# Identity products on TensorE at the phase boundaries of an FFN, attention, FFN kernel

### What does this kernel compute?

```python
x = x + 0.5 * ffn(layernorm(x))      # first FFN phase
x = x + attention(layernorm(x))      # attention phase
x = x + 0.5 * ffn(layernorm(x))      # last FFN phase, the same weights

def ffn(x):                          # x: (8, 512, 256)
    gf = global_net(x.mean(axis=1, keepdims=True), ...)
    out = x
    for _ in range(3):               # NUM_CYCLES
        h = gelu(out @ cn_w1 + cn_b1)        # 256 -> 256
        h = gelu(h @ cn_w2 + cn_b2)          # 256 -> 128
        h = gelu(h @ cn_w3 + cn_b3)          # 128 -> 64
        tf = sigmoid(h @ cn_w4 + cn_b4)      # 64 -> 1
        coupling = 0.1 + adaptive_range * (0.7 * gf + 0.3 * tf - 0.5) * 2.0
        out = out + coupling * twist(out)
    return out

def attention(x):                    # 16 heads of 64, 4 memory keys and values per head
    q, k, v = heads(x @ Wq), heads(x @ Wk), heads(x @ Wv)
    k, v = concat(mem_k, k), concat(mem_v, v)
    dots = einsum('bhid,bhjd->bhij', l2norm(q), l2norm(k)) * 10.0
    dots = einsum('hg,bgij->bhij', W_pre_th, dots)       # heads mixed, then causal mask
    dots = where(dots < 64th largest of its row, -max, dots)
    attn = einsum('hg,bgij->bhij', W_post_th, softmax(dots))
    out = merge(einsum('bhij,bhjd->bhid', attn, v) * head_scale)
    return (out * sigmoid(x @ Wg + bg)) @ Wo
```

### What does the change do?

A helper issues f32 matmuls of the identity with the identity, read four times over as 512 columns, into a PSUM bank whose contents are not read afterwards. It is called at the start and the end of both FFN phases and in the opening of the attention phase. Nothing waits for these matmuls, but TensorE takes its instructions in order. The calls issue 7 and 5 of them in the opening of the first FFN phase (9 and 5 in that of the last), 4 ahead of each of the last three turns back of either FFN phase, 8 at the end of the first FFN phase, and 6, 8, 5 and 4 in the attention opening.

```diff
+def keep_busy(nc, W, bank, times):
+
+    for _ in range(times):
+        nc.tensor.matmul(bank[:, 0:512], W.ident[:, :], W.ident[:, :].unsqueeze(1).to_broadcast([P, 4, P]), start=True, stop=True)
+
...
             if setup:
                 pe.wait_ge(setup.ident_made, 2)
+            keep_busy(nc, W, bank3, 7 if setup else 9)
             turn_in(0)
+            keep_busy(nc, W, bank3, 5)
             turn_in(1)
...
             for b in range(STEPS - NU + 2, B):
+                keep_busy(nc, W, bank3, 4)
                 turn_back(b)
             if setup:
                 pe.wait_ge(h2_ready, NU)
                 setup.turn_memory(pe, bank2)
+                keep_busy(nc, W, bank3, 8)
...
+            keep_busy(nc, W, bankM, 6)
             xT(0)
             tokens(0, "q", Wq)
             tokens(0, "k", Wk)
+            keep_busy(nc, W, bankM, 8)
             turn_qk(0, 0, "qT")
+            keep_busy(nc, W, bankM, 5)
             turn_qk(0, 1, "kT")
             for q in range(4):
                 score(0, q)
+            keep_busy(nc, W, bankM, 4)
             for n0 in range(0, NG + LAG, 2):
```

### What did one profiled run look like?

How to read it: one execution, slowest core, us unless ns; L and a number is a source line. 1 busy time by engine, 2 the same in 40 slices (tenths; PEclk the granted TensorE clock), 3 DMA queues, 4 the chain that set the end, 5 groups by cost and what they waited for, 6 DMA issues and landing times. The chain is left out here.

```text
span 2096.9 us, 56133 instructions
## 1 busy us (share of the span) xinstructions
PE 1952.4 (93%) x16059; PEld 1292.3 (62%) x16060; DVE 1668.8 (80%) x7716; ACT 1612.7 (77%) x4412; POOL 862.8 (41%) x2675
## 2 busy tenths in 40 slices
PE   7996789999999999999999999999999999996997
PEld 3433456676667666766676677666766776674433
DVE  6355389978997899789978997999699969985335
ACT  4553489978997899789968996899689978963554
POOL 3000454455445544554454445544554455421000
PEclk9997899999999999999999999999999999998998
DMA  5002012301230222122211221122112211213002
GB/s 170 26 1 95 12 33 53 79 18 45 61 73 18 62 55 60 26 54 68 45 33 48 68 48 29 48 68 48 29 48 68 48 26 46 66 45 95 0 1 80
DMA packets 113228, 104.78 MB, mean 50 GB/s; under 512 B 34449, under 2 KB 110865, under 8 KB 112913
## 3 DMA queue, kind: packets, MB, share of 16 engines
q1 hardware_dynamic: 108000, 96.65, 18.6%
q10 hardware_dynamic: 4912, 4.46, 0.7%
HBM read 19.14 MB, written 12.71 MB: 15 GB/s over the span
## 5 line engine op out<-in xcount | busy, mean ns | idle before, releaser
L1076 PEld LDWEIGHTS bankC<-R,E 128*128 128x128 f32 x2560 | 319.9, 192 | 49.7 <-issue 17.6
L1060 PE MATMUL bankB<-raw,mixpre 128*128 128x76 f32 (+37 forms) x1024 | 334.5, 421 | 13.6 <-DMA raw<-SC 12.3
L1076 PE MATMUL bankC<-R,E 128*128 128x128 f32 x2560 | 333.9, 277 | 11.5 <-POOL R L1452 11.5
L1557 DVE TENSOR_SCALAR_CACHE_REDUCE S<-S,minus_thr 128x68 f32<-128x68 f32 (+56 forms) x456 | 232.9, 511 | 110.9 <-POOL minus_thr L1436 110.1
L1427 POOL TENSOR_TENSOR S<-S,diagmask 128x8 f32<-128x8 f32 x512 | 120.2, 238 | 395.4 <-ACT S L1284 360.4
L1284 ACT ACTIVATE S<-bankB,aim_first 128x68 f32<-128x68 f32 (+56 forms) x456 | 227.3, 506 | 57.8 <-PE bankB L1060 56.9
L1452 POOL TENSOR_SCALAR R<-mixpost,rinv 128x128 f32<-128x128 f32 x512 | 199.3, 402 | 101.1 <-DVE rinv L1591 99.0
L1310 ACT ACTIVATE E<-S,nmax 128x12 f32<-128x12 f32 (+56 forms) x512 | 238.8, 523 | 0.0
L1060 PEld LDWEIGHTS bankB<-raw,mixpre 128*128 128x128 f32 x1024 | 160.2, 190 | 119.0 <-issue 94.4
L1646 DVE SCALAR_TENSOR_TENSOR E<-S,limit,E 128x68 f32<-128x68 f32 (+56 forms) x456 | 221.8, 521 | 8.6 <-ACT E L1310 4.7
L1049 PE MATMUL bankD<-KT,QT 64*64 64x132 f32 (+8 forms) x2304 | 177.4, 401 | 43.3 <-ACT qk L1214 29.4
(11 more groups left out here) (187 smaller groups left out, 4188.7 us busy)
## 6 DMA issues: line engine op xcount, KB each, us to landing
X_first<-in_L_attn_x_dram ACTq DMA_DIRECT2D x8, 512.0 KB, 9.9
x<-X_first SPq DMA_DIRECT2D x8, 512.0 KB, 2.9
xt<-x SPq DMA_DIRECT2D x32, 128.0 KB, 2.4
x<-xt SPq DMA_DIRECT2D x32, 128.0 KB, 2.4
X_last<-x SPq DMA_DIRECT2D x8, 512.0 KB, 7.5
out_dram<-X_last SPq DMA_DIRECT2D x8, 512.0 KB, 2.9
raw<-SC SPq DMA_DIRECT2D x8, 258.0 KB, 5.3
raw<-SC SPq DMA_DIRECT2D x8, 254.0 KB, 4.8
```

The lines of the kernel that those rows point to most:

```text
L1060: last = nc.tensor.matmul(bankB[n % 2][:, 0:wide(n)], W.mixpre[:, :], raw[n % RAWS][:, 0:wide(n)], start=True, stop=True)
L1076: last = nc.tensor.matmul(bankC[:, n % 2, jb * P:(jb + 1) * P], E[n % EBUFS][:, jb * P:(jb + 1) * P], R[n % RBUFS][:, :], start=True, stop ...
L1557: nc.vector.tensor_scalar(row, row, minus_thr[:, col(n)], None, ALU.add, ALU.max, accum_out=rmax[:, col(n)]).then_inc(max_done, 1)
```

### How long did it take before?

| what | value |
|---|---|
| time, median of 3 | 2099.31 us (2096.52 to 2101.4) |
| time of the profiled execution | 2098.69 us |
| span of the profiled execution | 2096.9 us |
| mean granted TensorE clock | 0.981 |
| PE busy | 1952.4 us (93%), 16059 instructions |
| DVE busy | 1668.8 us (80%) |
| ACT busy | 1612.7 us (77%) |
| POOL busy | 862.8 us (41%) |
| granted clock, PE busy at 180 to 185 us | 1.00, 3.39 of 5 us |
| at 185 to 190 us | 0.77, 2.44 of 5 us |
| at 190 to 200 us | 0.50, 4.73 of 10 us |
| at 200 to 210 us | 0.50, 3.14 of 10 us |
| at 210 to 220 us | 0.92, 6.69 of 10 us |
| at 2080 to 2090 us | 0.60, 4.67 of 10 us |

### What did the forecast say?

TensorE is busy nearly without a break inside phases; at seams, products buy back only half-clock time and cost what overshoots the waits. Losses of 5 + 2 + 0 + 2 = 9 us, less a little, gave 2107 us, range 2099 to 2112.

### Did it help?

Change in run time: +0.54%.

The changed kernel takes 2110.37 us (median of 6 runs, 2107.9 to 2113.15) against 2099.14 us (6 runs, 2096.52 to 2101.4): a ratio of 1.0054 with a 95% interval of 1.0043 to 1.0066. That is 11.2 us more. The profiled execution took 2109.31 us (before 2098.69), with a span of 2107.4 us (before 2096.9).

The account below looks back on a forecast made before the run.

Parts of the forecast that it names:

- Slower, and by about how much: Whole kernel: 2107 us, range 2099 to 2112 us; chances 0.70 slower, 0.18 no change, 0.12 faster.
- The price of one product: Each product is two 512-column records, about 0.86 us at full clock; four take 3.4 us, eight 6.9 us.
- The end of the first FFN phase: Seam before attention: last turn back about 2 us late, then eight products of 6.9 us; about 5 us lost.
- The end of the last FFN phase: End of the kernel's last FFN phase: the late last turn back repeats, 2 us lost.
- The attention opening: Start of the attention phase: products overshoot their waits; net of faster projections at full clock, 2 us lost.
- Both FFN openings: Starts of the first and last FFN phases: paced by VectorE, so about 0 lost.
- The way to the other side: Whole kernel: products fit the waits, block ends wait for stores, half-clock time returns; about 2093 us; chance of faster 0.12.

### Why was the prediction right, and where its sum was wrong?

**The cause.** The kernel became 11.2 us slower because the products take longer than the waits they fill, and TensorE takes them ahead of the real work. With the same 81 instructions in the same places but 4 columns each the kernel took 2098.71 us, as before. With 43 products, each call cut to about the length of its wait, it took 2093.89 us. The changed kernel took 2110.37 us. So neither the instructions nor the idea costs time: the counts do. With only the calls at the ends of the two FFN phases left the kernel lost 4.3 us, and with only those in the three openings 6.6 us.

**Slower, and by about how much: right.** The forecast was 2107 us, within 2099 to 2112 us; measured were 2110.37 us. The price of one product, 0.86 us worked out from the k projection of the kernel before, held: a call of four took 3.60 us and one of eight 7.13 us. The Trainium skill ("TensorE: Matmul & The Clock Gate", section "Architectural detail: the array is 16× 32×32, not 1× 128×128") says that TensorE's queue is a partial reorder window which can pull weight loads ahead of matmuls in flight. The trace agrees: the first weight load of the last turn back began at 200.13 us, during the last product of a call that had begun at 197.12 us. It does not help here, as the turn back's matmuls did not pass the products: the first of them started at 200.55 us, right behind the call.

**The end of the first FFN phase: right, with a slip in the sum.** Forecast were about 5 us lost, from a last turn back 2 us late and eight products that hold the block's end. Measured were 4.31 us, both in the full change and with the end calls alone. The forecast put the end of the block near 207 us, but its own terms give 195.7 + 2 + 1.1 + 6.9 = 205.7 us; with the end calls alone the last product ended at 206.3 us. In the full change it ended at 208.85 us, and the attention phase started at 209.11 us.

**The end of the last FFN phase: right in kind, too large.** Forecast were 2 us; measured were 1.4 us. The last turn back did start 2.3 us late against the turns before it, but it then took 1.04 us where it had taken 1.94 us. The sum had left that 0.9 us out.

**The attention opening: a term with the wrong size.** Forecast were 2 us lost, net of the faster projections. Measured were +0.75 us up to the first scores of the first tile's second half. What the calls of six, eight and five products overran (1.2, 3.4 and 1.1 us) was near the forecast. What came back was undercounted: besides 2.0 us in the first q projection, 2.1 us came back between the first mix of the heads and those scores, where the next tile's q projection took 3.67 us for 5.27 us, and half a microsecond before that mix. After the scores another 1.25 us were given back, but only 0.4 us of them in the tiles that follow. The other 0.8 us lie far behind, where the trace with 4-column products gives back as much, so they are not put down to the products. The loss depends on what stands ahead: with the calls at the phase ends taken out, the six products began at half clock, took 7.23 us for 5.39 us, and this opening cost 2.6 us.

**Both FFN openings: the step that failed.** The forecast called them paced by VectorE, about 0, and did not set the products against the wait that they stand in. They grew by 5.3 us of the 10.5 us by which the span grew.
- In the last FFN phase nine products were taken to fill the wait for the first normalised element. TensorE began them only 3.1 us after the phase's first load, behind a branch instruction of 3.7 us at the entry of the phase. The trace of the kernel before has that branch too, with 3.5 us, and leaves a wait of 6.4 us, where nine products take 7.7 us even at full clock. Part of them ran at half clock, and the call took 10.08 us. The first turn in came 4.1 us after its input was ready (1917.00 against 1912.90 us), and full clock afterwards recovered only part of it: +2.78 us, and +2.32 us again with the opening calls alone. With four products there, TensorE idled 0.71 us before the turn in, and this stage was 0.8 us shorter than before the change.
- In the first FFN phase the same kind of products cost 0.41 us in the run without the end calls, which is near the forecast, and 2.52 us in the profile of the full change. In neither does a call hold up the first layer. The first layer waits for the landing of the small constants, in the kernel before as well: it began at 16.48 us there, at 16.89 us in the run without the end calls and at 17.37 us in the full change. That is the whole 0.41 us and 0.9 us of the 2.52 us, and whether the products bear on the landing is not shown. The rest is the clock: the first layer at full clock is done earlier, so TensorE stands still for 2.72 us ahead of the third turn in, and that turn took 1.97 us for 1.09 us. In the run without the end calls the same idle time of 2.73 us left the clock up. So this half of the miss is in part chance, and only the last FFN phase shows twice that products overran.

**The way to the other side.** The prediction's counter-case was products that fit and half-clock time that comes back, for about 2093 us. The changed kernel did not get there, but the kernel with the cut counts did, with 2093.89 us. Whether the products fit decided the sign. The value of the clock came out near in total and not in its parts: the one trace of that kernel, the fastest of its nine executions and 5 us below their median, has 0.2 us won at each FFN end for the 0.9 us in the counter-case, and 5.5 us in the attention opening. At the last end the final addition was done 0.9 us earlier against the turns before it, but the store behind it took 3.5 us to land where it had taken 2.9 us.

The errors of the terms partly cancelled, and that is luck: 9 us came from 5 + 2 + 0 + 2, and the trace has 4.3 - 0.5 + 5.3 + 1.4 = 10.5 us. Three terms were too high by 3.8 us together, and the openings, put at nothing, made up for them.

### What carries over to other kernels?

Products that only hold TensorE's clock are free only while they end before the real work is ready: price one from a row of the same shape, take the start of the wait from the moment the engine can really begin, and leave some tenths of a microsecond over. The rounding must go down. The cut counts left 0.4 to 0.9 us idle ahead of most of the transposes that they stood before, and these ran at full clock; a product beyond the wait costs up to its full 0.86 us wherever TensorE is on the path. At a phase boundary the products also hold the barrier for every engine: the last one ended at 208.85 us and the next phase began at 209.11 us.

### What did the hardware show that was not expected?

- The same idle time does not always cost the clock. Ahead of the third turn in of the first FFN phase, 2.72 us of idle time were followed by a turn at half clock (1.97 us) in the full change. With the same opening but no calls at the phase ends, 2.73 us were followed by one at full clock (1.09 us), and so were 2.72 us with the cut counts. The Trainium skill ("TensorE: Matmul & The Clock Gate", section "What's actually happening") says that the point at which the clock rises varies, by where the first matmul lands. These traces agree: the seven products that open two of the kernels alike took 8.81 us in one and 8.01 us in the other, both from 1.55 us on. The point at which the clock falls varies too, and here it is worth about 1.6 us.
- TensorE's place in time reaches far behind a seam. With only the calls at the phase ends left, the attention phase after its opening was 3.1 us shorter than in the kernel before. The first gate projection and the third tile's q projection ran at a higher clock, and that gave 2.3 us; from then on the output projections kept their distance from those of before to 0.05 us over several tiles at a time, and in between moved by up to 0.5 us. So part of the difference between any two of these kernels is decided by where their first tiles meet the clock. Single executions of the kernel with the cut counts ranged from 2088.9 to 2095.46 us; that this is the reason is not shown.
- Products of 4 columns, with idle time between calls of them, did not keep the clock up: the turns back between them took 1.94 us. Their price did not shrink in proportion to their columns either: 16 records took 3.57 us at half clock, 0.22 us each, and 1.84 us in a call at full clock, 0.11 us each, against 0.43 us for 512 columns at full clock, which are 128 times as many.
- In the last FFN phase TensorE's first instruction came 3.1, 2.8 and 2.7 us after the first load of the phase in three executions, while in the attention phase it came 0.04 us after it. The traces show what holds TensorE: its branch instruction at the entry of the phase takes 3.4 to 3.7 us in all six kernels, and the same branch takes the other four engines 0.05 to 0.08 us. Why it is so long on TensorE alone was not tried and stays open.
